# Self-attention's q, k and v projections as three products of rounded halves

## The edit

The three weight matrices are loaded into buffers that are free at that time, and once, at the end of iteration 0, ScalarE rounds each into a high half and VectorE subtracts to get a low half. In each later iteration VectorE makes the halves of `tf` (`norm_split`: a rounding copy, then a subtraction), between its copy of a transposed score tile and its next row maxima. `P2q` waits for these halves. The jobs `P2q`, `P2k` and `P2v` now issue twelve fp32r matmuls of 128 x 256 each, where they issued four fp32 ones, which the trace shows as eight matmuls, two for each.

```diff
-        swqs, swks, swvs, swos = (sa(n, [P, KD, D]) for n in ("swq", "swk", "swv", "swo"))
+        swos = sa("swo", [P, KD, D])
+        swqs, swks, swvs = (pair(n, [P, KD, D]) for n in ("swq", "swk", "swv"))
+        nT = pair("norm_T", [P, KD, S])
...
+        sw_parts = [(q_parts[0], swqs), (q_parts[1], swks), (k_parts[0], swvs)]
...
+        def project_3(pe, job, lhs, rhs):
+
+            for j in range(2):
+                for k in range(KD):
+                    last = three(pe, bank(dense(job))[:, j, :], lhs, rhs, lambda m: m[:, k, j * P:(j + 1) * P],
+                                 lambda m: m[:, k, :], k == 0, k == KD - 1)
+            last.then_inc(dense_full[dbank[job]], 1)
...
             if job == "P2q":
-                pe.wait_ge(*is_free("P2T", i))
+                pe.wait_ge(norm_halves, i)
                 if first(i - 1):
-                    pe.wait_ge(ld_self, 80)
+                    pe.wait_ge(sw_lo, 1)
             if job == "P2v":
-                project_f32(pe, job, tf, swvs)
+                project_3(pe, job, nT, swvs)
             else:
-                project_f32(pe, job, swqs if job == "P2q" else swks, tf)
+                project_3(pe, job, swqs if job == "P2q" else swks, nT)
...
                 x_exp(i, 1)
+                if first(i):
+                    act.wait_ge(ld_self, 80)
+                    for src, (h, _) in sw_parts:
+                        last = act.activation(h[:, :, :], src[:, :, :].bitcast(F32), ACT.Copy)
+                    last.then_inc(sw_hi, 1)
...
+            def norm_split(i):
+                if not has(i - 1):
+                    return
+                dve.wait_ge(*is_free("P2T", i))
+                dve.tensor_copy(nT[0][:, :, :], tf[:, :, :]).then_inc(norm_hi, 1)
+                dve.wait_ge(norm_hi, i)
+                dve.tensor_tensor(nT[1][:, :, :], tf[:, :, :], f32(nT[0][:, :, :]), ALU.subtract)\
+                   .then_inc(norm_halves, 1)
...
                 xt_out(i, 2)
+                norm_split(i)
                 x_max(i, 4)
...
                 y_max(i, 7)
+                if first(i):
+                    dve.wait_ge(sw_hi, 1)
+                    for src, (h, low) in sw_parts:
+                        last = dve.tensor_tensor(low[:, :, :], src[:, :, :].bitcast(F32), f32(h[:, :, :]), ALU.subtract)
+                    last.then_inc(sw_lo, 1)
...
-            for dst, src in ((Wos, Wo.rearrange("h d n -> (h d) n")), (swqs, swq), (swks, swk), (swvs, swv), (swos, swo)):
-                sp.dma_start(dst[:, :, :], by_row(src)).then_inc(ld_self, 16)
+            for dst, src in ((Wos[:, :, :], Wo.rearrange("h d n -> (h d) n")), (swos[:, :, :], swo),
+                             *((m[:, :, :].bitcast(F32), w) for (m, _), w in zip(sw_parts, (swq, swk, swv)))):
+                sp.dma_start(dst, by_row(src)).then_inc(ld_self, 16)
```

More of the change, by code:

```diff
@@ L184, in xattn_moe @@
         ld_small, ld_x, ld_c, ld_r = sem("ld_small"), sem("ld_x"), sem("ld_c"), sem("ld_r")
-        w_hi, w_lo = sem("w_hi"), sem("w_lo")
+        w_hi, w_lo, sw_hi, sw_lo = sem("w_hi"), sem("w_lo"), sem("sw_hi"), sem("sw_lo")
+        norm_hi, norm_halves = sem("norm_hi"), sem("norm_halves")
         pool_consts, pool_rest = sem("pool_consts"), sem("pool_rest")
```

## The computation

```python
x = x + cross_attention(layernorm(x), ctx)        # 16 heads of 64
h = layer_norm(x, ln1_g, ln1_b)
q = ((h @ wq + bq) * 16 ** -0.5)                  # 256 x 256 weights, 16 heads of 16
k = h @ wk + bk
v = h @ wv + bv
x = x + softmax(q @ k.T) @ v @ wo + bo
x = x + experts(layer_norm(x, ln2_g, ln2_b))      # two of eight per token
```

## The kernel as it stood

| | us |
|---|---|
| median of three runs | 1803.17 |
| lowest, highest | 1802.67, 1806.99 |
| the profiled execution's own time | 1802.7 |
| its span in the trace | 1800.9 |
| TensorE busy (matmuls) | 1627.3, 90% of the span |
| VectorE busy | 1012.3, 56% |
| ScalarE busy | 903.9, 50% |
| GpSimd busy | 944.2, 52% |

### Profiler output for the unedited kernel

One profiled execution on the slowest core, in us unless ns is written; L12 is line 12 of the kernel. 1 busy time (PEld: TensorE's weight loads), 2 busy tenths in 40 slices (PEclk: granted clock), 3 DMA queues, 4 the chain that ended last, 5 costly groups with the idle time before them and its releaser, 6 DMA issues.

```text
span 1800.9 us, 36075 instructions
## 1 busy us (share of the span) xinstructions
PE 1627.3 (90%) x11975; PEld 1270.3 (71%) x11975; DVE 1012.3 (56%) x2361; ACT 903.9 (50%) x2390; POOL 944.2 (52%) x1018
## 2 busy tenths in 40 slices
PE   5999999999999999999999999998854699999996
PEld 4766676676767666676766667675532699999996
DVE  3455466666656566566656656565442655555542
ACT  3554545545364554536464454635211566666652
POOL 3554455554545545464554546455112577777773
PEclk8999999999999999999999999999655799999998
DMA  5011212131120213122120312202120544444332
GB/s 160 19 51 38 77 31 72 39 87 58 42 76 30 70 29 94 40 60 76 30 70 29 87 34 68 71 21 72 37 64 19 178 98 98 98 93 91 57 45 24
DMA packets 125215, 114.03 MB, mean 63 GB/s; under 512 B 30272, under 2 KB 120256, under 8 KB 125120
## 3 DMA queue, kind: packets, MB, share of 16 engines
q1 hardware_dynamic: 108736, 95.93, 18.3%
q0 software_dynamic: 16384, 16.86, 5.7%
HBM read 69.89 MB, written 42.60 MB: 62 GB/s over the span
## 4 chain that ended last, share of the span: by engine, by line
PE 64%; DVE 12%; issue 8%; ACT 6%; POOL 5%; DMA 3%; SPq 2%; DVEq 0%; POOLq 0%; ACTq 0%
PE dense L545 7%; PE dense L355 5%; PE dense L347 5%; PE scores L423 5%; PE dense L348 4%; PE dense L349 4%; PE scoresT L464 4%; PE attn_out L501 4%; ACT P_rows L892 3%; PE scores L439 3%; POOL P_rows L1657 3%; DVE neg_max L1197 3%; PE attn_out L348 2%; PE attn_out L349 2%; PE attn_out L347 2%
## 5 line engine op out<-in xcount | busy, mean ns | idle before, releaser
L1657 POOL TENSOR_SCALAR P_rows<-P_rows,rcx 128x256 f32<-128x256 f32 x512 | 465.1, 924 | 358.6 <-DVE rcx L1213 358.6
L892 ACT ACTIVATE P_rows<-scores,neg_max 128x256 f32<-128x256 f32 x512 | 235.6, 478 | 158.3 <-DVE neg_max L1197 158.3
L1197 DVE TENSOR_REDUCE neg_max<-scores 128x2 f32<-128x512 f32 x256 | 164.9, 686 | 68.0 <-PE scores L423 67.1
L916 ACT ACTIVATE PT<-scoresT 128x512 f32<-128x512 f32 x256 | 139.7, 603 | 122.7 <-PE scoresT L481 120.6
L1205 DVE TENSOR_REDUCE self_neg_max<-scores 128x2 f32<-128x512 f32 x256 | 164.1, 683 | 53.0 <-PE scores L439 52.9
L1525 DVE TENSOR_TENSOR Hl<-hid,Hh 128x512 fp32r<-128x512 f32 x128 | 86.1, 693 | 136.2 <-ACT Hh L1073 136.2
L464 PE MATMUL scoresT<-ident,P_rows 128*128 128x128 f32 x1024 | 140.4, 281 | 23.3 <-ACT PT L916 22.3
L423 PE MATMUL scores<-KT,QT 64*128 64x256 f32 x1024 | 147.2, 406 | 13.2 <-ACT self_out_T L877 6.1
L464 PEld LDWEIGHTS scoresT<-ident,P_rows 128*128 128x128 f32 x1024 | 112.5, 142 | 51.2 <-issue 25.0
L501 PE MATMUL attn_out<-PT,Vx 128*64 128x256 f32 x1024 | 140.6, 396 | 0.9 <-DVE PT L1221 0.9
L1725 POOL DMA_INDIRECT out_rows<-ys,idx x64 | 114.5, 1789 | 49.5 <-DVE ys L1541 31.9
(11 more groups left out here) (246 smaller groups left out, 4379.4 us busy)
## 6 DMA issues: line engine op xcount, KB each, us to landing
self_q<-self_q_rows SPq DMA_DIRECT2D x64, 192.0 KB, 3.5
self_k<-self_k_rows SPq DMA_DIRECT2D x64, 192.0 KB, 4.1
self_q_rows<-q_parts_hi SPq DMA_DIRECT2D x64, 128.0 KB
self_k_rows<-k_parts_hi SPq DMA_DIRECT2D x64, 128.0 KB
w1s<-in_L_ffn_w SPq DMA_DIRECT2D x8, 1024.0 KB, 5.3
w2s<-in_L_ffn_w SPq DMA_DIRECT2D x8, 1024.0 KB, 7.6
xt<-in_x SPq DMA_DIRECT2D x16, 256.0 KB, 3.0
ct<-in_ctx SPq DMA_DIRECT2D x16, 256.0 KB, 2.7
```

The lines of the kernel that those rows point to most:

```text
L892: last = act.activation(PN[:, r, s, q, :], bank(Sn[s])[:, q, :], ACT.Exp, bias=nm[:, q, h:h + 1], accum_out=den[:, r, 2 * s + q:2 * s + q ...
L916: act.activation(PT[:, 2 + 2 * (u % 2) + s, :], Sp[s][:, :], ACT.Exp, scale=YS).then_inc(scoresT_free[s], 1)
L1197: dve.tensor_reduce(nm[:, :, 2 * t + s], bank(Sn[s]), AX_X, ALU.max, negate=True)\
L1657: last = pool.tensor_scalar(PN[:, t % 2, s, q, :], PN[:, t % 2, s, q, :], rcx[:, t % 2, 2 * s + q:2 * s + q + 1], None, ALU.mult)
```

## Forecast, written ahead of the run

The prediction took TensorE to bound the kernel where the change acts. A gain of 3 to 8 us in sixteen sequences, less 1.5 us once, left about 4 us: 1799 us, range 1793 to 1804.5.

## Timing with the edit

Change in run time: +0.26%.

Over 20 runs of each kernel the median went from 1803.17 us to 1809.35 us. The ratio of after to before is 1.0026, with a 95% interval from 1.0018 to 1.0035: slower by 0.26%, some 4.7 us. The profiled execution of after has a span of 1809.7 us, 8.8 us more than the one of before.

What follows compares the result with a forecast made beforehand.

Steps and rivals of the forecast that it cites:

- its sum: Whole kernel: 3 to 8 us gained in sixteen sequences, less 1.5 us once, leaves about 4 us, so 1799 us.
- Each projection gives 0.29 us on TensorE: The q, k and v projections: twelve matmuls of halves take 1.63 us on TensorE instead of 1.92 us in fp32.
- q waits 0.1 to 0.4 us for the halves: Before q's projection: TensorE waits for VectorE's two operations, about 0.4 us, or under 0.1 us if copying costs half.
- v's gain only lengthens a wait: Behind v's projection: scores already wait 0.22 us for VectorE's maxima, so v's 0.29 us mostly lengthens that wait.
- 0.2 to 0.5 us per sequence, 3 to 8 us in all: Loop over sixteen sequences: 0.58 us gained for q and k, less 0.1 to 0.4 us of waiting, per sequence.
- VectorE's maxima, up to 1.1 us later behind the halves, might hold up ScalarE: Slower case: late maxima delay ScalarE's exponentials and TensorE's transposes, about 0.8 us per sequence beyond the gain, about 1812 us.
- Once, 1.5 us for the weights' halves: Once: three subtractions for the weights' halves, estimated 2.1 us, precede VectorE's next work; 1.5 us is charged.

## Afterwards

### Why the prediction was wrong

The main cause of the slowdown is that the added matmuls moved code behind them. The change lengthened TensorE's instruction list by 192 instructions, and the loop of the experts' part, which it does not touch, came to a place from which its branch back stalls. In the trace that cost 7.8 us: stops of 1.65 and 2.68 us, then the granted clock at 0.50 for six microseconds. With 64 idle instructions more (waits for a semaphore that is long since set), so that the shift was 256, the stops vanished and the ratio to the kernel before fell from 1.0026 to 0.9982; the old kernel with 192 idle instructions, and none of the change, showed the stops and a ratio of 1.0051. The step of the forecast that failed is its sum: it added up only the work that the change touches, about 4 us of gain, and put the code behind it at nothing without a reason. That gave 1799 us with a range of 1793 to 1804.5; the measured 1809.35 us lies outside. With the loop's place put back the ratio of 0.9982 makes 1799.9 us of the same start, so the rest of the sum held.

What the branch back waited for, the packets show: with the stop the instruction queue moved 66 packets of 16 KB, without it 57, in programs of nearly the same length (36506 and 36570 instructions on their pages), and in the pass behind the branch eight packets with the stop and none without. That agrees with a fetch of instructions. By what rule the chip fetches them again, no run shows; the size of the loop alone does not decide it, since the same 800 matmuls and 800 weight loads a pass stalled at one place and not at another.

Step by step, what the prediction claimed:

- **Each projection gives 0.29 us on TensorE.** Right: q's fell from 1.92 to 1.60 us.
- **q waits 0.1 to 0.4 us for the halves.** Right: 0.19 us in one iteration in the middle of the loop, 2.2 us in 12 waits that the profile puts down to them. The copy out of SBUF took 0.43 us, the one out of PSUM that it was estimated by 0.69 us.
- **v's gain only lengthens a wait.** Right: the wait for the maxima behind it grew from 2.3 to 7.1 us in all, and with v back in one fp32 product the kernel was no slower, ratio 0.9976 against 0.9982, both with the loop at a place without stops, and with overlapping intervals.
- **0.2 to 0.5 us per sequence, 3 to 8 us in all.** Right: 0.38 us, 4.5 us in twelve periods of the loop; at that rate fourteen give 5.3 us.
- **VectorE's maxima, up to 1.1 us later behind the halves, might hold up ScalarE.** They did not: in the same iteration ScalarE's exponentials still began when ScalarE was done with the work ahead of them, and TensorE's wait ahead of its transposes for ScalarE's copies stayed as it was, 22.3 us in all before and 22.4 after.
- **Once, 1.5 us for the weights' halves.** Too small: it was 3.2 us, and 3.3 in the kernel with the loop's place put back. From the product of biases in iteration 0 to the first store of q, before and after (first start, last start):

```profile
L626 PE MATMUL attn_out<-swo,self_neg_max x4: 379/380/380, 51.6 to 52.3; 128*128 128x256 f32 x4
...
L1822 SPq DMA_DIRECT2D self_q_rows<-q_parts_hi x64: 565/566/744, 123.1 to 1301.9; - x64
```

```profile
L638 PE MATMUL attn_out<-swo,self_neg_max x4: 379/379/379, 53.8 to 54.4; 128*128 128x256 f32 x4
...
L1855 SPq DMA_DIRECT2D self_q_rows<-q_parts_hi x64: 565/566/744, 128.5 to 1300.1; - x64
```

That is 71.5 us against 74.7. In this first pass TensorE has little else to do, and the wait ahead of q's product is laid bare:

```profile
119.24 1.97 PE L355 MATMUL dense<-affine_T,swq 128*128 128x256 f32 x8 [0.73 <-ACT affine_T L920]
121.14 1.08 PE L501 MATMUL attn_out<-PT,Vx 128*64 128x256 f32 x8
```

```profile
123.78 0.55 PE L351 MATMUL dense<-norm_T_hi,swq_hi 128*128 128x256 f32 x1 [2.18 <-issue]
...
126.61 1.08 PE L513 MATMUL attn_out<-PT,Vx 128*64 128x256 f32 x8
```

```profile
122.84 0.84 DVE L1280 TENSOR_TENSOR norm_T_lo<-affine_T,norm_T_hi 128x512 fp32r<-128x512 f32 x1
```

The profile calls this wait "issue" too, but it is not a stop for instructions: VectorE's low half ended at 123.68 us and the product began at 123.78. The wait grew by 1.45 us, and the product behind it ran at a granted clock of 0.50, in 2.83 us instead of 1.90. The weights' halves cost about 1 us before that: one wait for ScalarE grew from 0.83 to 1.79 us.

The sum that the runs give is -5.3 us in the loop, +3.2 once and +7.8 at the branch: +5.7, where the measured ratio says +4.7 (3.2 to 6.3). Without the branch it is -2.1; the kernel with its loop put back measured -3.3 us, with an interval from -0.4 to -6.0. A single trace cannot tell this to the microsecond, since it holds chance as well, and so do the 8.8 us between the two profiled spans. The same product of biases, at 51.6 us before and 53.8 after, began at 54.6 us in the old kernel with idle instructions, which does the same work up to there; and one period near the loop's end took 71.5 us in one of these two traces of the old kernel's work and 67.2 us in the other.

Open stays which places of the loop are bad. Three were run: moved by 192 instructions against the kernel before, the loop stalled, in two kernels; unmoved, and moved by 256 in two other kernels, it did not. Why, and whether any shift but 256 would have helped, no run shows.

### What to carry to other kernels

A change of a few microseconds can be undone by code that it only pushes along: where a long loop follows in the list of the engine that bounds the kernel, compare the waits ended by "issue" and the packets of the instruction queue before and after, in all and in the stretch behind the branch. Idle instructions where the engine waits anyway, enough to make the shift 256 instructions, told this apart from the change here, and mended it. Matmul time saved ahead of a wait for another engine was worth nothing here, and the new wait for the halves cost more in the first pass (1.45 us and a low clock) than in the steady loop (0.19 us).

### What the runs showed of the hardware

A stop of 4.3 us at a loop's branch cost 7.8 us, since TensorE's granted clock then stood at 0.50 for some six microseconds; with 4.0 us of stops and a low clock of about three in another kernel it was 5.9 us. A program of nearly the same length with that stop moved nine or ten 16 KB packets of instructions more, eight of them in the pass behind the branch, where a loop of 800 matmuls and 800 weight loads a pass that did not stall fetched none. Rounding 128x512 fp32 to fp32r on VectorE took 0.43 us from SBUF to SBUF, a copy of that shape out of PSUM 0.69 us.
